# A grouped softmax whose negative maximum is a minimum of negated scores, and a tile's row turn moved within the iteration

## What was changed

The masked reduction of the scores is taken with a factor of -1 and a minimum, so that it leaves negated scores and the negative maximum; the exponential gets a scale of -1, and the negation with its semaphore goes. In the part of the loop from iteration 15 on, TensorE's turn_x and ScalarE's copy_x of a tile, both at lag 5, stand near the end of the iteration's lists and no longer ahead of the turn and copy of the rope output.

```diff
@@ merged_pe, iterations from E_BEHIND on
                 at_head(i, 1, 1, turn_counts)
                 at_head(i, 1, 0, weighted_values)
-                at_tile(i, 5, turn_x)
                 at_step(i, 1, turn_rows)
                 at_step(i, 3, project)
                 at_head(i, 0, 1, head_scores)
                 at_head(i, 1, 1, weighted_values)
                 at_tile(i, 6, queries)
                 at_step(i, 1, scores)
                 at_step(i, 2, turn_probs)
+                at_tile(i, 5, turn_x)
                 at_head(i, 0, 0, turn_counts)
@@ merged_act
-                act.wait_ge(neg_max, s + 1)
-                act.activation(sl, sl, ACT.Exp, bias=m_t[:, s % 2, g:g + 1], accum_out=d_t[:, s % 2, g:g + 1]).then_inc(exps_done, 1)
+                act.wait_ge(s_read, s + 1)
+                act.activation(sl, sl, ACT.Exp, bias=m_t[:, s % 2, g:g + 1], scale=-1.0, accum_out=d_t[:, s % 2, g:g + 1]).then_inc(exps_done, 1)
...
                 at_head(i, 1, 1, unpack_first)
-                at_tile(i, 5, copy_x)
                 at_step(i, 1, copy_rows)
                 at_head(i, 0, 0, count_probs)
                 at_step(i, 2, copy_probs)
+                at_tile(i, 5, copy_x)
                 at_head(i, 0, 0, unpack_first)
@@ merged_dve
-            def masked_max(s):
+            def masked_negated(s):
...
                         ins = dve.tensor_tensor_reduce(S1[:, s % 2, g * P:g * P + P], psum[:, B_S + par, j * P:j * P + P],
-                                                       causal1, 1.0, -3e38, ALU.add, ALU.max, m_t[:, s % 2, g:g + 1])
+                                                       causal1, -1.0, 3e38, ALU.add, ALU.min, m_t[:, s % 2, g:g + 1])
                 ins.then_inc(s_read, 1)
-
-            def negative(s):
-                dve.wait_ge(s_read, s + 1)
-                dve.tensor_scalar(m_t[:, s % 2, :], m_t[:, s % 2, :], -1.0, None, ALU.mult).then_inc(neg_max, 1)
...
             for i in range(E_BEHIND, ITERATIONS):
-                at_step(i, 2, negative)
                 at_tile(i, 5, tile_normalise)
```

More of the change, by code:

```diff
@@ L537, in build @@
         raw_ready, straight_ready, crossed_ready, rope_done = sem("raw_ready"), sem("straight_ready"), sem("crossed_ready"), sem("rope_done")
-        qk_turned, s_full, s_read, neg_max = sem("qk_turned"), sem("s_full"), sem("s_read"), sem("neg_max")
+        qk_turned, s_full, s_read = sem("qk_turned"), sem("s_full"), sem("s_read")
         exps_done, recip_ready, probs_ready = sem("exps_done"), sem("recip_ready"), sem("probs_ready")
@@ L993, in merged_dve @@
                 at_tile(i, 7, query_units)
-                at_step(i, 1, masked_max)
+                at_step(i, 1, masked_negated)
                 at_tile(i, 6, query_max)
-                at_step(i, 1, negative)
                 at_tile(i, 6, query_unit)
```

## The computation

```python
def _L1_attn_ref(x, ...):
    ...
    scores = jnp.einsum('bkgsd,bktd->bkgst', qg, k) * SCALE
    scores = scores * key_weights.reshape(1, NUM_KV, GROUP, 1, 1)
    scores = jnp.where(causal, scores, -jnp.inf)
    a = jax.nn.softmax(scores, axis=-1)
    o = jnp.einsum('bkgst,bktd->bkgsd', a, v)
    ...
def _L1_xattn_ref(x, cond, ...):
    ...
    attn = jnp.einsum('bhqd,bhkd->bhqk', q, k)
    attn = jax.nn.softmax(attn.astype(jnp.float32), axis=-1)
    attn = _fq_unsigned(attn, axis=-1)
    out = jnp.einsum('bhqk,bhkd->bhqd', attn, v)
    ...
x = _layernorm(x + _L1_attn_ref(x, ...), axis=-1)
x = _layernorm(x + _L1_xattn_ref(x, ctx_2048, ...), axis=-1)
```

## Baseline

| what | number |
|---|---|
| time, median of 3 runs (lowest, highest) | 985.23 us (982.79 to 989.76) |
| the profiled execution: its own time, its span | 984.91 us, 983.1 us |
| busy in the span: PE, DVE, ACT, POOL | 852.5, 638.3, 526.9, 313.5 us |
| mean granted clock of TensorE | 0.92 |
| negation L877: number, mean in 460 to 800 us | 64 in all, 419 ns |
| copy of the probabilities L772 | 0.60 us |
| turn of a tile's rows L659 (two matmuls) | 0.42 us |
| copy of a tile's turned rows L782 | 0.37 us |
| projection L651, four matmuls, at 580.25 us | 1.03 us |

### One profiled run, no edit

How to read it: one execution, slowest core, us unless ns; L and a number is a source line. 1 busy time by engine, 2 the same in 40 slices (tenths; PEclk the granted TensorE clock), 3 DMA queues, 4 the chain that set the end, 5 groups by cost and what they waited for, 6 DMA issues and landing times.

```text
span 983.1 us, 17674 instructions
## 1 busy us (share of the span) xinstructions
PE 852.5 (87%) x5718; PEld 560.0 (57%) x5719; DVE 638.3 (65%) x1774; ACT 526.9 (54%) x1287; POOL 313.5 (32%) x478
## 2 busy tenths in 40 slices
PE   7888899999969988898888988889876558999996
PEld 3775775666746655555555555555543327446665
DVE  1644636455456679988889889898987764622225
ACT  2313113222256678897888978889886772122220
POOL 2312100000567745444454444544531001200004
PEclk9879979999989999999999999999995557899998
DMA  9100000113400000000000000000008301011112
GB/s 355 65 1 1 1 1 1 43 43 125 209 1 1 1 2 1 2 2 1 2 1 2 2 1 2 1 2 2 1 2 362 152 22 44 27 43 43 43 49 91
DMA packets 14846, 42.94 MB, mean 44 GB/s; under 512 B 2608, under 2 KB 9776, under 8 KB 13616
## 3 DMA queue, kind: packets, MB, share of 16 engines
q1 hardware_dynamic: 13440, 38.22, 10.3%
q0 software_dynamic: 768, 2.10, 0.7%
q10 hardware_dynamic: 560, 1.64, 0.5%
HBM read 35.92 MB, written 6.03 MB: 43 GB/s over the span
## 4 chain that ended last, share of the span: by engine, by line
PE 54%; ACT 17%; DVE 15%; issue 11%; POOL 2%; DMA 1%; DVEq 0%; ACTq 0%; POOLq 0%; SPq 0%
PE psum L1362 19%; ACT probs_zone L755 7%; PE psum L1184 5%; ACT early L800 5%; PE psum L626 4%; ACT early L807 4%; PE psum L1139 3%; PE psum L685 3%; PE psum L634 3%; PE psum L1194 3%; DVE early L967 2%; PE psum L651 2%; PE psum L436 1%; DVE probs_zone L871 1%; PE psum L609 1%
## 5 line engine op out<-in xcount | busy, mean ns | idle before, releaser
L961 DVE TENSOR_REDUCE mx_t<-psum 128x1 f32<-128x1024 f32 x128 | 156.1, 1220 | 33.7 <-PE psum L685 32.4
L800 ACT ACTIVATE early<-psum,nb_t,sq_all 128x1024 uint8<-128x1024 f32 x128 | 153.9, 1203 | 2.1 <-POOL nb_t L1058 1.7
L755 ACT ACTIVATE probs_zone<-probs_zone,region 128x128 f32<-128x128 f32 x256 | 99.2, 391 | 10.6 <-DVE region L877 10.6
L609 PE MATMUL psum<-region,XT 128*128 128x384 f32 x256 | 98.9, 510 | 1.2 <-DVE region L852 1.2
L1058 POOL TENSOR_SCALAR nb_t<-mx_t,nsq_all 128x1 f32<-128x1 f32 x128 | 33.9, 265 | 193.5 <-DVE mx_t L961 190.5
L685 PE MATMUL psum<-kspT,early 64*128 64x512 bf16 x256 | 56.2, 429 | 44.8 <-DVE early L967 28.1
L967 DVE CAST early<-psum 128x512 f16<-128x512 uint8 x128 | 87.1, 681 | 2.3 <-PE psum L693 2.2
L807 ACT ACTIVATE early<-psum 128x512 f16<-128x512 uint8 x128 | 75.2, 587 | 20.2 <-PE psum L693 20.2
L1362 PE MATMUL psum<-early,region 128*128 128x256 f32 (+4 forms) x464 | 76.5, 356 | 5.0 <-DVE region L1773 3.4
L1362 PE MATMUL psum<-XT,early 128*128 128x512 f32 (+1 forms) x152 | 71.8, 631 | 6.2 <-DMA XT<-in_xT 5.3
L1362 PEld LDWEIGHTS psum<-early,region 128*128 128x128 f32 (+3 forms) x464 | 66.0, 197 | 16.8 <-issue 6.1
(11 more groups left out here) (255 smaller groups left out, 1648.0 us busy)
## 6 DMA issues: line engine op xcount, KB each, us to landing
early<-in_fc SPq DMA_DIRECT2D x16, 256.0 KB, 2.8
region<-in_w_dn SPq DMA_DIRECT2D x1, 4096.0 KB, 32.7
region<-in_w_qkv SPq DMA_DIRECT2D x1, 3072.0 KB, 11.7
region<-in_WoT SPq DMA_DIRECT2D x1, 2048.0 KB, 19.4
early<-x_slots SPq DMA_DIRECT2D x16, 128.0 KB, 2.2
x_slots<-H SPq DMA_DIRECT2D x1, 1920.0 KB, 19.4
y_slots<-early SPq DMA_DIRECT2D x15, 128.0 KB, 1.7
region<-in_b_qkv SPq DMA_DIRECT2D x1, 1536.0 KB, 14.9
```

The source lines that it names most:

```text
L609: ins = pe.matmul(psum[:, B_ROWS, 0:QKV], XT[:, k, b * P:b * P + P], w_qkv[:, h, k, :], start=(k == 0), stop=(k == KD - 1))
L755: act.activation(sl, sl, ACT.Exp, bias=m_t[:, s % 2, g:g + 1], accum_out=d_t[:, s % 2, g:g + 1]).then_inc(exps_done, 1)
L800: act.activation(c_t[:, g % 2, :], scores_at(g), ACT.Exp, bias=nb_t[:, g % 2:g % 2 + 1], scale=sq_all[:, b, h:h + 1], accum_out=sums_t[:, ...
L961: dve.tensor_reduce(mx_t[:, g % 2:g % 2 + 1], scores_at(g), AX, ALU.max).then_inc(maxed, 1)
```

## Measured

About level: a run takes 0.49% less time than it did.

| | before | after |
|---|---|---|
| median of 18 runs each | 983.9 us (980.52 to 990.11) | 979.91 us (974.09 to 985.93) |
| ratio, 95% interval | | 0.9951 [0.9928, 0.9974] |
| profiled execution, its time and span | 984.91, 983.1 us | 977.95, 976.1 us |

The change takes 0.5% off, 4.8 us by the ratio (2.6 to 7.1 by its interval); 14 us were forecast. The changed code runs only in the merged loop; ahead of it two traces of the kernel before already differ by 2.0 us (first copy of rope output at 283.3 and 285.3 us), so spans alone do not price it.

The account below looks back on a forecast made before the run. Ordinary merged-loop iterations were taken as bound by a chain over ScalarE and TensorE, VectorE nearly full. Moving the turn gives 11 us and dropping the negation 3, so 985 - 14 = 971; predicted 972 us, range 964 to 980.

Parts of the forecast that it names:

- The iteration in which rows are turned takes 3.1 us more than an ordinary one, and the change takes that away.: Merged loop, iteration turning a tile's rows: 9.70 us against 6.61, from TensorE's 1.69 us wait and slow products behind it.
- The turn behind the copy of the probabilities costs 1.3 us.: End of the turning iteration: wait 0.60, turn 0.42, copy 0.37, with latencies, less overlap, estimated at 1.3 us added.
- 3.1 - 1.3 = 1.8 us, times six, 11 us.: Net gain of moving the turn in the merged loop: 1.8 us in each of six turning iterations, 11 us.
- Leaving out the negation gives 3 us.: VectorE, iterations with the query's quantisation: 0.35 us saved once or twice for each of seven tiles, 3 us.
- On the other side: the clock falls at the new wait.: TensorE idle before the next rows, clock falls, VectorE late: 4 us over an ordinary iteration, six tiles, about 990 us.

## Review

### Why the prediction was wrong

An iteration is measured here from one unpacking of counts on ScalarE to the next; an ordinary one takes 6.6 us, and once in eight, in six tiles, it also turns a tile's rows. A fall means that TensorE's granted clock went from its full level (1.00) to half.

The main cause: moving the turn of a tile's rows to the end of the iteration bought nothing, since it traded a wait worth 1.0 us per tile for another of 1.0 us. With the turn alone moved the kernel took 984.51 us against 984.32 us, ratio 1.0006 [0.9976, 1.0037]. All of the 0.5% that the whole change took off (979.91 us against 983.9 us) comes with the negation: with it alone left out the kernel took 981.27 us against 984.32 us, ratio 0.9955 [0.9930, 0.9979]. The median of 979.91 us lies just inside the stated range of 964 to 980, but the forecast gain of 14 us was three times the measured 4.8, and its larger part, the move, gave nothing.

- *"The iteration in which rows are turned takes 3.1 us more than an ordinary one, and the change takes that away."* This term failed; what the move takes away is a wait worth 1.0 us. The trace of before had 9.7 us in four of the six tiles and 8.33 and 8.24 in the other two, so that 3.1 times six was too much even there. The 3.1 us held three things. First, 1.45 us was work at half clock: a second trace of the same kernel took 8.24 us at that place and not 9.70, with the same idle time of 1.7 us, and its granted clock was 1.00 from 572.3 to 577 us, where the first trace had 0.64, a mix of 1.00 (2.4 GHz) and, from 573 to 576 us, 0.50 (1.2 GHz). The first trace had that in four of the six tiles, the second in none. Second, 0.6 us stays in the turning iteration and the next also where the wait is gone; the normalisation of the tile stands on the chain with 0.24 us of it, the rest is not placed. Third, the wait: with the rows turned in another bank, so that it goes and nothing replaces it, the turning iteration and the next took 14.82 us together and not 15.83: of 1.7 us of idle time 1.0 us is won, as VectorE's list ends last behind it. The Trainium skill, page "TensorE: Matmul & The Clock Gate", section "Part 1: The HAM clock gate", says that the clock is set "based on how busy the PE has been recently" and lists two states, 1.2 and 2.4 GHz; the traces agree on the levels, with a granted clock of 0.50 and 1.00, and show that the same work with the same idle time of 1.7 us fell in one execution and held in another.
- *"The turn behind the copy of the probabilities costs 1.3 us."* About right: from the turn of the probabilities to the unpacking it took 2.16 us after the change and 1.18 us with the turn in another bank, so 1.0 us. With the turn alone moved and the clock held, the two iterations took 15.84 to 15.86 us, 1.0 us over the 14.82 us.
- *"3.1 - 1.3 = 1.8 us, times six, 11 us."* The balance was 0 to -0.1 us per tile with the negation kept, and 0.25 us with it gone (15.57 us after the change, 15.82 us with the negation alone left out), so at most 1.5 us. The two halves help each other: with the turn alone moved, or in another bank, the chain that ended last runs over VectorE's list in that iteration, with the negation's 0.45 us in it, and with the old wait in place leaving the negation out changed that iteration by nothing (8.24 us against 8.25).
- *"Leaving out the negation gives 3 us."* The measured 4.4 us (2.1 to 6.9) holds this number, but the places were wrong, and the traces place only 1.2 to 1.6 us, so that the agreement is in part luck. The forecast's own count, 0.35 us once or twice in each of seven tiles, is 2.5 to 4.9 us. In the first 15 iterations I had it on the chain hardly ever, but ScalarE waited up to 0.8 us for it there and 0.2 us without it, and every second iteration fell from 4.62 to 4.35 us, 1.5 us in twelve. Of these 1.15 us were lost again in the iteration where the second part of the loop (from iteration 15 on) begins: in both traces without the negation TensorE fell to half clock there and the projection took 1.91 us, in all six traces with it the clock held and it took 1.03. In the two iterations of each tile in which VectorE is full it gave 0.06 and 0.15 us, not 0.35 to 0.45. Where the other 3 us come from is open.
- *"On the other side: the clock falls at the new wait."* It does in some tiles: with the turn alone moved, two of six next iterations took 9.25 us and not 7.79, with a granted clock of 0.57 for 4 us; after the change one of six. Falls came in the old order too, so the traces do not show them as a cost of the move. But with the turn alone moved three of twelve executions took 991.9 to 993.0 us, more than any of 26 before (at most 989.6), so that it may fall more; how often each order falls in each tile is not shown.

### What to carry to other kernels

Before a long iteration is booked as a wait, compare its instructions' lengths with those of an ordinary one: what is stretched at half clock is not the wait's, and a second trace tells whether it comes each time. A wait for a shared bank moved behind another reader of the same bank can be paid again, as here; a bank that is free at that moment removes it (973.32 us against 984.73 us here, with no instruction more). Where two engines take turns as the last one, a small saving on one can show only after the other's wait has gone. And a saving is counted to the end of the loop and not where it is seen: here 1.15 of 1.5 us were lost again two iterations on, at half clock.

### What was not expected of the hardware

In the iteration of the turn VectorE's product L859 takes 0.96 us in the kernel after, where it takes 0.49 us in other iterations, while GpSimd's sum of the tile's rows and a bias runs:

```profile
565.47 0.49 DVE L859 TENSOR_TENSOR region<-region,late 128x320 f32<-128x320 f32 x1
...
571.78 0.73 POOL L1061 TENSOR_TENSOR XB<-X,biases 128x256 f32<-128x256 f32 x1
...
571.90 0.96 DVE L859 TENSOR_TENSOR region<-region,late 128x320 f32<-128x320 f32 x1
```

The sum ends at 572.51 us, and the product ends 0.35 us later, as if it had mostly stood still until then. In before the same product began later beside the same sum: where the two overlapped it took up to 0.76 us (0.75 from 394.01 us on, the sum ending at 394.41), and it too ended 0.35 us behind the sum. The Trainium skill, page "SBUF — State Buffer", section "SBUF: two separate sides", says that VectorE with two inputs in SBUF and GpSimd that reads SBUF lock a shared pair of ports against each other for a whole instruction; these rows agree, as the product ends 0.35 us behind the sum whether it began 0.12 or 0.33 us after the sum's start. With the turn in another bank the product stands on the chain that ended last with 0.90 us, so there it cost up to 0.5 us. What it cost in the kernel after was not measured by itself.
